# Three PSUM banks shared by row maxima and small jobs, and another order of TensorE's work within an attention step

### What is the reference?

```python
x = x + L0_xattn(layernorm(x), ctx, ctx)   # differential: attn1 - lambda * attn2, then RMS norm and a projection
x = x + L0_ffn(layernorm(x))               # 8 experts of 512, top 2
x = x + L1_xattn(layernorm(x), ctx, ctx)   # biases on q, k, v, o
x = x + L1_ffn(layernorm(x))               # 8 experts of 512, top 2
# in every attention, for each head:
attn = softmax(q @ k.T * scale)            # 256 x 512
out = attn @ v
```

### What does the change do?

Banks 4, 5 and 7 form one pool. A static plan, made when the program is built, gives every maximum and every job a bank of the pool, the one that it expects to be free first (a maximum is taken to hold its bank for 3 uses of the pool, a job for 5), and notes which use held the bank before; TensorE waits for that use to be emptied. TensorE's order within a step becomes: maximum of half 0, scores of half 1, outputs, maximum of half 1, scores of half 0, jobs. ScalarE copies the outputs of a unit at step 17 of the unit instead of 18. The instructions that read a maximum or a job read its planned bank.

```diff
+BANKS = (4, 5, 7)
-P_O, P_OT, P_ON, P_PROJ = 18, 25, 31, 33
+P_O, P_OT, P_ON, P_PROJ = 17, 25, 31, 33
...
+        self.bank, self.before = {}, {}
+        free, held = dict.fromkeys(BANKS, 0), {}
+
+        def take(use, lasts):
+
+            b = min(BANKS, key=free.get)
+            self.bank[use], self.before[use] = b, held.get(b)
+            held[b] = use
+            free[b] = len(self.bank) + lasts
+
         for g in self.span:
+            if self.step(g, A_MAX) is not None:
+                for f in range(2):
+                    take(("max", 2 * self.step(g, A_MAX) + f), 3)
             for job in self.jobs(g):
                 self.order[job] = len(self.order)
+                take(job, 5)
...
+            def bank_of(use):
+
+                last = layer.before[use]
+                if last and last[0] == "max":
+                    pe.wait_ge(z["mx_taken"], last[1] + 1)
+                elif last:
+                    pe.wait_ge(z["job_taken"], layer.order[last] + 1)
+                return ps[:, layer.bank[use], :]
+
             def job(name, u):
                 no = layer.order[(name, u)]
                 if no:
                     pe.wait_ge(z["job_taken"], no)
+                misc = bank_of((name, u))
+                misc_bf = misc.bitcast(BF16)
...
-            def scores(g):
+            def score_pair(g, f):
...
                 for i in range(2):
-                    for f in range(2):
-                        rows = stack[HALF * f:HALF * f + HALF, slot, s // KT * 2 + i]
-                        nc.tensor.matmul(score[g % 2][:, 2 * f + i, :], rows[:, kt * P:(kt + 1) * P], rows[:, NK:KQ],
-                                         start=True, stop=True).then_inc(z["qk_done"], 1)
+                    rows = stack[HALF * f:HALF * f + HALF, slot, s // KT * 2 + i]
+                    nc.tensor.matmul(score[g % 2][:, 2 * f + i, :], rows[:, kt * P:(kt + 1) * P], rows[:, NK:KQ],
+                                     start=True, stop=True).then_inc(z["qk_done"], 1)
...
-                if m:
-                    pe.wait_ge(z["mx_taken"], 2 * m + f - 1)
                 rows = stack[HALF * f:HALF * f + MROW, slot, s // QT]
-                nc.tensor.matmul(maxs[f], rows[:, NK + t * P:NK + (t + 1) * P], rows[:, 0:NK],
+                nc.tensor.matmul(bank_of(("max", 2 * m + f)), rows[:, NK + t * P:NK + (t + 1) * P], rows[:, 0:NK],
                                  start=True, stop=True).then_inc(z["mx_ready"], 1)
...
-                if layer.step(g, 0) is not None:
-                    scores(g)
                 for f in range(2):
                     if m is not None:
                         maximum(m, f)
+                    if layer.step(g, 0) is not None:
+                        score_pair(g, 1 - f)
+                    if f == 0 and p is not None:
+                        outputs(p)
                 for name, u in layer.jobs(g):
                     job(name, u)
-                if p is not None:
-                    outputs(p)
```

More of the change, by code:

```diff
@@ L297, in build @@
                  ps[:, 2:4, :].rearrange("p b (i n) -> p (b i) n", i=2)]
-        maxs = [ps[:, 4, :], ps[:, 5, :]]
         oacc = ps[:, 6, :].rearrange("p (f n) -> p f n", f=2)
-        misc = ps[:, 7, :]
-        misc_bf = misc.bitcast(BF16)
         w_first = sem("w_first")
@@ L753, in project @@
                                        (slice(NK, KQ), rest_q, bias_q, 2))
-                src = misc[:, 0:cols.stop - cols.start]
+                src = ps[:, layer.bank[(name, u)], 0:cols.stop - cols.start]
                 act.wait_ge(z["job_ready"], no + 1)
@@ L771, in take @@
                 act.wait_ge(z["job_ready"], layer.order[(name, u)] + 1)
+                misc = ps[:, layer.bank[(name, u)], :]
+                misc_bf = misc.bitcast(BF16)
                 if name == "ct":
@@ L850, in chain_op @@
                 if i == 0:
+                    misc = ps[:, layer.bank[("rs", u)], :]
                     V.tensor_copy(G, misc[:, 0:QT * E].rearrange("p (t e) -> p t e", e=E)).then_inc(z["job_taken"], 1)
@@ L853, in chain_op @@
                 if i == CHAIN_A:
+                    misc = ps[:, layer.bank[("rc", u)], :]
                     V.tensor_copy(t_count[:].rearrange("p k t e -> p (k t e)"), misc[:, 0:2 * QT * E]
@@ L910, in maximum @@
                     dve.wait_ge(z["mp_step"], MAX_PARTS * (c - 1))
-                nc.vector.tensor_reduce(row_max[:, c % 2, t, 4 * f + h:4 * f + h + 1], maxs[f], axis=AX.X,
+                nc.vector.tensor_reduce(row_max[:, c % 2, t, 4 * f + h:4 * f + h + 1],
+                                        ps[:, layer.bank[("max", 2 * m + f)], :], axis=AX.X,
                                         op=ALU.max, negate=True).then_inc(z["mx_taken"], 1)
@@ L916, in take_outputs @@
                 second = layer.diff and u % 2 == 1
-                got = misc.rearrange("p (m c) -> p m c", c=16)
+                got = ps[:, layer.bank[("ot", u)], :].rearrange("p (m c) -> p m c", c=16)
                 den = got[:, :, HD:HD + 1].rearrange("p (t m) c -> p t (m c)", t=QT)
@@ L947, in add_residual @@
                 rows = x_all[:, QT * b:QT * b + QT, :]
-                nc.vector.tensor_tensor(rows, misc[:, 0:NQ].rearrange("p (t c) -> p t c", t=QT), rows, ALU.add
+                nc.vector.tensor_tensor(rows, ps[:, layer.bank[("proj", u)], 0:NQ].rearrange("p (t c) -> p t c", t=QT), rows, ALU.add
                                         ).then_inc(z["job_taken"], 1)
```

### What did one profiled run look like?

The page is one execution under the profiler, slowest core; times in us unless marked ns, Lnnn a source line. Parts: engine busy times, 40 slices in busy tenths (PEclk is TensorE's granted clock), DMA queues, the critical chain, the costliest instruction groups (busy, mean ns, idle before and its releaser), DMA issues.

```text
span 1131.4 us, 22742 instructions
## 1 busy us (share of the span) xinstructions
PE 963.6 (85%) x7545; PEld 442.2 (39%) x7545; DVE 764.2 (68%) x2058; ACT 614.9 (54%) x897; POOL 413.6 (37%) x674
## 2 busy tenths in 40 slices
PE   4899999999999999874999947899999994499992
PEld 2133333333333333352666622233333332266662
DVE  4878788888888888435444438778899965444444
ACT  2167777777777777761333321377777672233331
POOL 5234444444434341331222224224455435122221
PEclk9999999999999999986999975599999996699997
DMA  4155452222222212110111133112444200111114
GB/s 125 47 153 155 111 142 61 86 60 83 64 81 62 82 53 63 54 48 24 44 38 39 41 105 94 41 53 67 102 114 103 81 12 29 27 40 41 41 37 123
DMA packets 82468, 79.98 MB, mean 71 GB/s; under 512 B 10604, under 2 KB 74324, under 8 KB 82356
## 3 DMA queue, kind: packets, MB, share of 16 engines
q1 hardware_dynamic: 70948, 45.38, 15.3%
q0 software_dynamic: 11408, 33.15, 9.7%
HBM read 28.09 MB, written 21.60 MB: 44 GB/s over the span
## 4 chain that ended last, share of the span: by engine, by line
PE 57%; DVE 26%; issue 7%; ACT 3%; SPq 2%; DMA 2%; POOLq 2%; POOL 1%; ACTq 0%; DVEq 0%
DVE row_max L911 18%; PE ps L1379 13%; PE ps L699 10%; PE ps L713 10%; PE ps L687 6%; PE ps L1401 4%; PE ps L1390 3%; PE ps L626 2%; POOLq L1557 2%; ACT s_act L1344 2%; DVE x_all L545 1%; PE ps L635 1%; PE ps L632 1%; DVE xn L974 1%; SPq L1286 1%
## 5 line engine op out<-in xcount | busy, mean ns | idle before, releaser
L911 DVE TENSOR_REDUCE row_max<-ps 128x1 f32<-128x512 f32 x768 | 494.9, 682 | 113.0 <-PE ps L699 110.0
L805 ACT ACTIVATE probs<-ps 128x1024 f32<-128x1024 f32 x384 | 390.5, 1024 | 129.1 <-PE ps L687 123.9
L699 PE MATMUL ps<-stack 62*128 62x512 bf16 x768 | 239.3, 407 | 48.4 <-DVE row_max L911 41.6
L713 PE MATMUL ps<-probs,vpad 128*32 128x256 f32 x3072 | 251.7, 397 | 1.1 <-ACT outT L799 0.9
L1379 PE MATMUL ps<-w_exp,s_rowsT 128*128 x312 | 155.8, 623 | 6.4 <-ACT s_act L1344 4.0
L687 PE MATMUL ps<-stack 64*128 64x256 bf16 x1536 | 154.2, 279 | 2.8 <-DMA stack<-max_rows 2.8
L1315 POOL DMA_INDIRECT results<-s_out,s_place x78 | 74.7, 957 | 220.7 <-DVE s_dest L1537 169.0
L1338 ACT COPY s_hidT<-ps 128x512 f32<-128x512 f32 x78 | 45.6, 585 | 161.8 <-PE ps L1390 161.8
L699 PEld LDWEIGHTS ps<-stack 62*128 62x128 bf16 x768 | 63.2, 95 | 161.3 <-DVE row_max L911 126.2
L1525 DVE COPY s_out<-ps 128x128 f32<-128x128 f32 x78 | 22.7, 291 | 138.3 <-PE ps L1401 138.3
L687 PEld LDWEIGHTS ps<-stack 64*128 64x128 bf16 x1536 | 44.7, 95 | 163.9 <-issue 101.0
(11 more groups left out here) (199 smaller groups left out, 985.6 us busy)
## 6 DMA issues: line engine op xcount, KB each, us to landing
stack<-parts SPq DMA_DIRECT2D x96, 128.0 KB, 3.4
rows_in<-zero_rows POOLq DMA_DIRECT2D x21, 520.0 KB, 4.4
w_exp<-in_L_ffn_w_dram POOLq DMA_DIRECT2D x40, 256.0 KB, 3.5
stack<-parts SPq DMA_DIRECT2D x48, 192.0 KB, 3.9
stack<-parts SPq DMA_DIRECT2D x96, 64.0 KB, 3.7
s_rows<-rows_in SPq DMA_DIRECT2D x78, 65.0 KB, 1.8
ctx_sb<-in_ctx_dram SPq DMA_DIRECT2D x16, 256.0 KB, 2.8
w_exp<-results SPq DMA_DIRECT2D x32, 128.0 KB, 3.0
```

The costliest lines, as they stand in the source:

```text
L699: nc.tensor.matmul(maxs[f], rows[:, NK + t * P:NK + (t + 1) * P], rows[:, 0:NK], start=True, stop=True).then_inc(z["mx_ready"], 1)
L713: ins = nc.tensor.matmul(oacc[32 * i:32 * i + 32, col, :], vpad[:, col, pp, kt, i, :], probs[:, p % 4, i, :], start=(s == 0), stop=(s % 8 ...
L805: nc.scalar.activation(probs[:, g % 4], score[g % 2], ACT.Exp, scale=SCALE).then_inc(z["exp_done"], 1)
L911: nc.vector.tensor_reduce(row_max[:, c % 2, t, 4 * f + h:4 * f + h + 1], maxs[f], axis=AX.X, op=ALU.max, negate=True).then_inc(z["mx_taken ...
```

### What were the times without the change?

| | |
|---|---|
| time, median of 3 runs | 1130.48 us (1128.99 to 1134.33) |
| profiled execution, own time | 1133.24 us |
| its span in the profile | 1131.4 us |
| mean granted TensorE clock | 0.932 of full speed |
| TensorE busy | 963.6 us (85%) |
| VectorE busy | 764.2 us (68%) |
| ScalarE busy | 614.9 us (54%) |
| GpSimd busy | 413.6 us (37%) |

### What did the forecast say?

The prediction took VectorE and TensorE, holding each other up over the maxima's banks, to bound the attention steps. Its one term, some 40 us of VectorE's wait, gave 1130 - 40 = 1090 us, range 1050 to 1130 us.

### Faster or slower?

Run time went up by 0.54%.

The changed kernel took 1138.93 us (median of 16 runs, 1131.25 to 1140.89) against 1130.38 us for the kernel before (here also the median of 16). The ratio is 1.0054, with a 95% interval of 1.0038 to 1.0070: slower by half a per cent. The profiled execution took 1137.63 us, its span 1135.9 us.

A forecast was written before the change was run, and what follows sets the result against it.

The forecast's parts named there:

- That VectorE and TensorE hold each other up over the maxima's banks, and that a third bank loosens this: Attention steps: VectorE idles 0.28 us a step, nearly all for maxima matmuls, while TensorE's weight loads wait 30.1 us for reductions.
- That the pool lends a bank to the maxima and at worst leaves them two: Attention steps: maxima get a third bank where no job holds it; in more than half of the steps two remain.
- That the maxima, spaced half a step apart, would give VectorE a third of its wait back, some 40 us, and the time with it: All 384 attention steps: of VectorE's 110.0 us wait for maxima, a bit over a third returns, some 40 us.
- the two reductions of a step as 2 x 682 ns = 1.36 us: Attention steps between 150 and 350 us: VectorE's two reductions take 1.36 us of each 1.74 us step.
- That ScalarE has room although the scores are complete later: Attention steps: ScalarE needs about 1.03 us of a step for its exponential, so later scores still leave it room.
- The strongest way to the other side, 1150 us, since maxima take over a job's bank and wait for ScalarE: Attention: maxima wait for an exponential and the job's copy; 0.05 us more per step gives 1150 us; chance of slower 0.12.
- The rival's other half: Attention steps: later scores delay the exponentials, counted within the 0.05 us more for each of 384 steps.

### Why was the prediction wrong?

The prediction was 1090 us, some 40 us faster; measured were 1138.9 us, 0.54% slower. A maximum here is a 128x512 score tile that TensorE writes and VectorE reduces to row maxima; a job is one of TensorE's smaller tasks (a projection, a transpose, routing); a unit is 16 steps of the attention.

**The main cause is the bank plan of the pool: 90 of the 242 jobs that take over a bank were planned onto the one that a maximum of the same step had just filled, so that TensorE, which goes through its program in order, stood until VectorE had reduced it, while 221 of the 768 maxima got a bank last given out only one or two uses before and were hardly relieved.** Against the new order with the banks of before (1130.8 us), TensorE's jobs waited 12.3 us for reductions instead of 0, and its maxima 38.2 us instead of 40.2 us. Changing the one line of the plan that decides both, so that every use takes the bank given out longest ago (the oldest-bank plan), brought these waits down to 0.7 us and 14.9 us and made the changed kernel 32.4 us faster (1106.5 us); the pool without the new order became 84.0 us faster (1187.2 to 1103.2 us). How much of this each of the two parts is worth by itself was not tried.

- *That VectorE and TensorE hold each other up over the maxima's banks, and that a third bank loosens this:* right, given a plan that does lend it. With the oldest-bank plan and the old order, the pool alone gave 1103.2 us against 1130.4 us before, 2.3% faster, and VectorE's wait for maxima fell from 110.0 us to 83.4 us.
- *That the pool lends a bank to the maxima and at worst leaves them two:* this is the step that failed first. It counted banks for the maxima and put the jobs' waits at nothing. The plan reckons a maximum to hold its bank for three uses of the pool and a job for five, so after a job the two other banks serve the maxima, and the next job often gets the one whose maximum is two uses old: the first maximum (half 0) of its own step, often not reduced yet. A job that had never waited for VectorE now does. At one key projection in layer 1 TensorE stood for 0.69 us, and VectorE then waited 1.00 us for the next maximum; with the oldest-bank plan the first wait was gone and the second 0.39 us.
- *That the maxima, spaced half a step apart, would give VectorE a third of its wait back, some 40 us, and the time with it:* this is the only term of the sum, and it failed too. In the changed kernel the wait fell by 22.9 us (110.0 to 87.1 us) and the time rose. The order alone, with the banks of before, cut the wait from 110.0 us to 73.4 us, 36.6 us, about what was forecast, and yet took 1130.8 us against 1131.7 us, no change that can be measured. In its trace, whose span is 6.5 us shorter, the stretches with a full pipeline got 13.1 us and 8.2 us shorter, the last units of the two layers, with what follows them up to the experts, 7.2 us and 3.6 us longer, and the start 3.6 us longer (at a granted clock of 0.87 there instead of 1.00). VectorE's busy time also rose from 764.2 us to 779.3 us, so not all of its wait could turn into time saved. The prediction also took the two reductions of a step as 2 x 682 ns = 1.36 us; they overlap, and 148.9 us of busy time in 115 steps is 1.29 us a step.
- *That ScalarE has room although the scores are complete later:* not contradicted while maxima set the pace, false in the last unit of each layer, which has none. There the split scores (two pairs with the outputs between them, instead of four matmuls in a row) made 15 steps take 23.4 us in the changed kernel instead of 19.5 us in layer 0, and 20.0 us instead of 16.8 us in layer 1. With the scores together in those units alone they took 20.6 us and 16.4 us. With the order alone the first of the two is 26.6 us, and in the changed kernel with the oldest-bank plan 27.1 us: there TensorE ran for about half of it at the lower of its two clock levels, 1.2 GHz (mean granted clock 0.74 and 0.75, against 0.93 in the changed kernel). Why the clock fell there stays open.
- *The strongest way to the other side, 1150 us, since maxima take over a job's bank and wait for ScalarE:* the side was right, its main reason wrong. Under the oldest-bank plan maxima take over a job's bank after three uses, under the plan of the change nearly always after four or five, and the time fell. In the changed kernel it was jobs that waited for maxima. The rival's other half, exponentials delayed by the later scores, did show in the last units.

The new order does save the change from worse: it puts the maximum of half 0 half a step ahead of the jobs, so its reduction is often done. In the old order the same plan cost 1187.2 - 1130.4 = 56.8 us; in the new one, 1138.9 - 1130.8 = 8.1 us over the order with fixed banks. The Trainium skill ("PSUM — Partial Sum Buffer", section "PSUM bank collisions raise a hardware error") wants PSUM guarded by semaphores by bank and quadrant, or more simply by bank, and, in "Engine vs sequencer instructions", says that matmuls start and complete in program order. The trace agrees at that key projection: it starts only once the reduction of its bank is over, and its 0.69 us stop holds up the maximum behind it.

What stays open: the copy of the outputs a step sooner was not tried by itself, nor the oldest-bank plan together with whole scores in the last units. If their gains of 32.4 us and 13.1 us simply added up, that kernel would take 1138.9 - 45.5 = 1093.4 us, an estimate close to the 1090 us forecast. With the scores of a step together between the maxima of an otherwise unchanged new kernel, the time rose by 18.8 us although ScalarE waited less (108.6 us instead of 164.2 us); TensorE's busy time rose from 948.7 us to 983.0 us, but that the whole loss is the lost overlap of a maximum with the scores of the other half was only argued.

### What carries over to other kernels?

When buffers of two kinds of work are pooled, list for every use which use held its buffer before and who must empty it; a use that had no wait can get one on the engine that sets the pace, and a use that was to gain a buffer may get none. A static plan that gives out the buffer handed out longest ago is the one to try first: one line was worth 2.8% here (1138.9 to 1106.5 us). And an order that suits the full pipeline must be read again in the steps that lack one of its parts.

### What did the runs show of the hardware?

Reductions in a row overlap a little: two take 1.25 us from the start of the first to the end of the second (one such pair in the changed kernel), and one alone 0.69 us, so two apart take 1.38 us. Spacing the maxima costs VectorE some of this: the busy time of the 768 reductions is 494.9 us in the kernel before and 505.7 us with the new order alone.

The normalisation of the queries' rows (`xn`, 32 instructions on VectorE) took 581 ns in the mean before and 751 ns in the changed kernel, with the same shapes:

```profile
L999 DVE TENSOR_SCALAR xn<-x_all,x_mv,x_rstd 128x128 f32<-128x128 f32 x32 | 22.8, 751 | 3.5 <-POOL x_rstd L1146 3.5
```

These instructions share their time with GpSimd's work on the keys. One example from the timeline of the changed kernel; the row of VectorE holds two of them, of 0.83 us and 0.76 us, and the second meets a GpSimd cast at 833.76:

```profile
832.53 1.16 POOL L1083 TENSOR_TENSOR rest_k<-rest_k,parts 128x512 f32<-128x512 f32 x1 [2.14 <-ACT rest_k L783]
832.95 1.50 DVE L999 TENSOR_SCALAR xn<-x_all,x_mv,x_rstd 128x128 f32<-128x128 f32 x2
```

In the kernel before, the same two took 0.34 us, meeting only the last 0.25 us of the first GpSimd instruction, and 0.75 us beside the cast. In both traces the four of the 32 that met no GpSimd instruction took 0.34 to 0.35 us each, and each of the other 28 ended 0.08 to 0.09 us after a GpSimd instruction that had begun before it or at most 0.07 us after it; in none of them was VectorE done before GpSimd. The Trainium skill ("GPSIMD Engine Reference", section "1. Specifications") says that GpSimd shares its SBUF interfaces with VectorE and contends with some forms of VectorE instructions; these durations agree with that, though no run took GpSimd's work away.
